# New orders of the engines' steps on the even cores, VectorE's code jump moved on the odd cores

### What does this kernel compute?

```python
x = x + mamba(layernorm(x))       # causal convolution, state scan over 1024 tokens, gate
x = x + ffn(layernorm(x))
x = x + attention(layernorm(x))   # reaches only the first 16 tokens of each batch; elsewhere its bias
x = x + ffn(layernorm(x))         # the same weights as before

# mamba, x of width 256 after its input product, 16 states:
xc = silu(conv_b + sum(xpad[:, k:k + T] * conv_w[:, k] for k in range(4)))
delta = softplus(delta_raw @ W_dt + b_dt)
h = exp(delta * A) * h + delta * B * xc            # one step per token
y = (sum over the states of h * C + D * xc) * silu(z) @ W_out

# ffn, weights w of -1, 0, 1, hidden width 512:
h = silu(tlin(x, w1)) * tlin(x, w2)
h = gelu(tlin(h, h1)); h = gelu(tlin(h, h2)); out = tlin(h, w3)
```

### Which lines change?

Even cores (`FIRST`): all four lists are in new orders, with the same steps except for two things. `C.wl0` is now VectorE's, behind `C.wh0`; GpSimd keeps `C.wl1` to `C.wl3`, and its memset `S.cut` now stands ahead of `C.wl3`. The products without a reader change from 24 early and 13 late ones (7, 4 and 2 at three places) to 6 early and 28 late ones at 16 places between the steps of A and B. Odd cores (`SECOND`): VectorE jumps to its far part after 23 steps (behind `P.blo`) instead of 28 (behind `M.blo`); 13 products without a reader instead of 3, at three places instead of one. The parts of the lists that the text speaks of:

```diff
@@ FIRST["pe"] @@
-A.C3 A.sum0 A.B4 S.fm0 N.dt1 N.dt0 A.C4 S.fv0 A.sum1 A.B5 A.C5 C.warm107 C.count A.B6 A.sum2 S.gp1 S.vp0 S.gp0 A.C6 S.vp1 A.sum3
-A.B7 A.C7 A.sum4 B.B0 C.warm104 B.C0 A.sum5 B.B1 S.gp3 S.gp2 A.sum6 B.C1 S.vp3 A.sum7 S.vp2 B.B2 B.C2 S.h0 B.B3 C.warm102 B.C3
+M.dt0 M.dt1 N.px0 N.px1 N.pz0 N.pz1 N.xp A.B0 A.C0 S.sum A.B1 A.C1 N.dt1 N.dt0 A.B2 A.sum0 A.C2 S.out C.count A.B3 C.warm101
+A.sum1 C.warm101 A.C3 S.fm0 C.warm101 A.B4 C.warm102 A.C4 S.fv0 A.sum2 C.warm101 A.B5 A.sum3 C.warm102 A.C5 C.warm101 A.B6
+C.warm101 S.gp0 A.C6 S.gp1 S.vp0 A.B7 S.vp1 A.sum4 C.warm102 A.C7 A.sum5 C.warm102 B.B0 S.gp2 S.vp2 B.C0 S.gp3 S.vp3 C.warm101
+B.B1 A.sum6 C.warm102 B.C1 A.sum7 B.B2 C.warm103 B.C2 C.warm104 B.sum0 C.warm101 B.B3 S.h0 C.warm103 B.C3 A.out B.B4 S.h3 B.C4
...
@@ FIRST["act"] @@
-S.exps M.ab1 M.ab0 M.re1 M.se M.re0 M.sl N.sx1 C.rest2 C.rest3 N.sx0 N.sz1 A.dec0 A.cc0 A.dec1 A.dec2 N.sz0 A.cc1 A.dec3 A.cc2
-A.cc3 A.dec5 A.dec4 N.re1 S.fs0 N.re0 N.ab0 S.fl0 N.ab1 S.fr0 A.cc4 N.se N.sl A.dec7 A.cc5 A.dec6 S.si0 A.cc6 S.si1 A.cc7 B.dec0
-B.dec1 B.cc0 B.dec2 B.cc1 S.si3 S.si2 B.dec3 B.dec4 B.cc2 S.gt1 S.ge1 S.ge0 S.gt0 B.cc3 B.dec5 S.ge2 S.ge3 B.cc4 S.gt3 S.gt2
+S.exps M.re0 M.ab0 M.re1 M.ab1 M.se M.sl C.rest2 N.sx0 C.rest3 N.sx1 N.sz0 N.sz1 A.dec0 A.dec2 A.cc0 A.dec1 A.dec3 A.cc1 N.re1
+N.re0 N.ab1 N.ab0 N.se N.sl A.cc2 A.dec4 A.dec5 A.cc3 S.fs0 A.cc4 S.fl0 S.fr0 A.dec6 A.dec7 A.cc5 A.cc6 S.si0 S.si1 B.dec1 A.cc7
+B.dec0 S.si2 B.cc0 B.dec2 B.cc1 S.si3 B.dec3 B.dec4 B.cc2 S.gt1 S.gt0 S.ge1 S.ge0 B.cc3 B.dec5 S.gt3 S.ge3 B.cc4 S.gt2 S.ge2
...
-B.ge5 B.gt7 B.ge6 B.gt5 B.gt6 B.ge7 A.si5 A.si4 A.si7 A.si6 B.gg6 B.gg5 B.gg4 A.ge4 A.gt5 A.ge5 A.gt4 A.gt6 B.gg7 A.ge7 A.ge6
+B.gt5 B.ge5 B.ge6 B.gt6 B.gt7 B.ge7 A.si5 A.si4 B.gg5 A.si6 A.si7 B.gg7 B.gg6 B.gg4 A.ge4 A.gt4 A.gt5 A.ge5 A.gt6 A.gt7 A.ge6
...
@@ FIRST["dve"] @@
-C.pick C.aneg C.conv S.norm C.wh0 S.bhi S.bdr S.blo M.norm C.wh1 S.re1 S.re0 S.dl S.dx C.wh2 S.sd0 C.wh3 S.sd1 S.su1 M.bdr M.bhi
-M.blo S.su0 S.ss0 S.ss1 M.dl S.sg1 S.sg0 M.dx N.bhi A.u0 C.some A.scan0 S.y1 A.u1 A.keep0 S.y0 A.scan1 S.yz A.keep1 A.u2 N.blo
-A.scan2 S.res A.keep2 A.u3 N.bdr A.scan3 A.u4 A.keep3 A.scan4 S.fn0 A.u5 A.keep4 S.fh0 A.scan5 S.fx0 C.known A.u6 N.dl A.keep5
+C.pick C.conv C.aneg S.norm C.wh0 C.wl0 S.bhi S.blo S.bdr C.wh1 S.re0 S.re1 M.norm C.wh2 S.dl S.dx S.sd1 S.sd0 S.su0 M.bdr S.su1
+M.bhi M.blo C.wh3 S.ss1 S.ss0 M.dl S.sg0 S.sg1 M.dx N.bhi A.u0 A.scan0 A.keep0 C.some N.blo N.bdr S.y1 A.u1 S.y0 A.scan1 S.yz
+A.keep1 A.u2 A.scan2 S.res A.keep2 A.u3 A.scan3 A.keep3 A.u4 A.scan4 S.fn0 A.u5 A.keep4 S.fh0 A.scan5 S.fx0 C.known A.u6 A.keep5
...
@@ FIRST["pool"] @@
-S.pad C.wl0 M.hist C.wl1 C.wl3 C.wl2 S.cut A.g0 A.g1 A.pa0 A.g2 A.pa2 A.g3 T.bd1 A.g4 A.pa4 A.g5 A.g6 A.pa6 T.qpad A.g7 B.g0
-B.pa0 B.g1 B.g2 B.g3 B.pa2 B.g4 A.ob T.cgroup B.g5 T.bd2 B.pa4 B.g6 B.pa6 B.g7 T.bd0 T.kblk B.ob T.vblk1 T.vblk0
+S.pad M.hist T.qpad T.bd1 T.bd2 T.bd0 C.wl1 C.wl2 T.cgroup S.cut C.wl3 A.g0 A.pa0 A.g1 A.g2 A.pa2 A.g3 A.g4 A.pa4 A.g5 A.g6
+A.pa6 A.g7 B.g0 B.pa0 B.g1 B.g2 A.ob B.g3 B.pa2 B.g4 B.pa4 B.g5 B.g6 B.pa6 B.g7 B.ob T.kblk T.vblk0 T.vblk1
@@ SECOND["pe"] @@
-C.warm103 B.sum A.sum C.count B.out A.out B.fm0 A.fm0 B.fv0 A.fv0 B.vp0 B.gp0 B.gp1 B.vp1 A.gp1 A.vp1 A.gp0 A.vp0 B.vp2 B.vp3
+C.warm106 B.sum A.sum C.count C.warm103 B.out A.out B.fm0 A.fm0 B.fv0 A.fv0 C.warm104 B.vp0 B.gp0 B.gp1 B.vp1 A.gp1 A.vp1 A.gp0
...
-NEAR = {"pe": 27, "act": 24, "dve": 28, "pool": 10}
+NEAR = {"pe": 27, "act": 24, "dve": 23, "pool": 10}
```

More of the change, by code:

```diff
@@ L60 @@
     "pe": """
-C.warm6 S.cent C.taps S.var C.warm1 S.px1 S.px0 S.pz1 M.cent S.pz0 S.xp M.var S.dt1 S.dt0 S.B M.px1 M.px0 M.pz1 C.warm4 M.pz0
-C.warm2 M.xp C.warm6 M.dt1 M.dt0 C.warm1 C.warm4 N.px1 S.C N.px0 N.pz1 N.xp A.B0 A.C0 S.sum A.B1 N.pz0 A.C1 A.B2 S.out A.C2 A.B3
-A.C3 A.sum0 A.B4 S.fm0 N.dt1 N.dt0 A.C4 S.fv0 A.sum1 A.B5 A.C5 C.warm107 C.count A.B6 A.sum2 S.gp1 S.vp0 S.gp0 A.C6 S.vp1 A.sum3
-A.B7 A.C7 A.sum4 B.B0 C.warm104 B.C0 A.sum5 B.B1 S.gp3 S.gp2 A.sum6 B.C1 S.vp3 A.sum7 S.vp2 B.B2 B.C2 S.h0 B.B3 C.warm102 B.C3
@@ L65 @@
[L65 to L68, removed]
@@ L69 @@
-B.fv1 A.dn0 T.pt2 B.gp5 T.diff B.vp5 B.gp4 B.vp4 T.att2 B.vp7 T.ow B.gp7 B.vp6 B.gp6 A.fm1 A.fv1 B.h4 B.h7 B.h6 A.gp5 A.vp4
-A.vp5 A.gp4 B.hh4 B.hh7 A.vp7 A.gp7 A.gp6 A.vp6 B.hh6 A.h4 A.h7 A.h6 B.dn1 A.hh4 A.hh6 A.hh7 A.dn1
+C.taps C.warm2 S.cent S.var M.cent S.px1 S.px0 S.pz1 S.pz0 S.xp M.var C.warm4 S.dt0 S.dt1 S.B M.px1 M.px0 M.pz1 M.pz0 M.xp S.C
+M.dt0 M.dt1 N.px0 N.px1 N.pz0 N.pz1 N.xp A.B0 A.C0 S.sum A.B1 A.C1 N.dt1 N.dt0 A.B2 A.sum0 A.C2 S.out C.count A.B3 C.warm101
+A.sum1 C.warm101 A.C3 S.fm0 C.warm101 A.B4 C.warm102 A.C4 S.fv0 A.sum2 C.warm101 A.B5 A.sum3 C.warm102 A.C5 C.warm101 A.B6
@@ new lines @@
+C.warm101 S.gp0 A.C6 S.gp1 S.vp0 A.B7 S.vp1 A.sum4 C.warm102 A.C7 A.sum5 C.warm102 B.B0 S.gp2 S.vp2 B.C0 S.gp3 S.vp3 C.warm101
+B.B1 A.sum6 C.warm102 B.C1 A.sum7 B.B2 C.warm103 B.C2 C.warm104 B.sum0 C.warm101 B.B3 S.h0 C.warm103 B.C3 A.out B.B4 S.h3 B.C4
+S.h2 B.sum1 B.B5 B.C5 A.fm0 B.sum2 B.B6 S.hh0 B.sum3 B.C6 S.hh2 B.B7 S.hh3 A.fv0 S.dn0 B.sum4 T.co B.C7 T.vo B.sum5 T.ci T.vi
+B.sum6 B.sum7 A.gp1 A.vp1 T.q T.v T.k A.vp0 A.gp0 T.kk T.vv A.vp3 A.gp3 A.gp2 A.vp2 T.ck B.out T.vk B.fm0 T.vit B.fv0 T.qq0
@@ L71 @@
+T.rep T.cq0 T.vq0 B.gp1 B.gp0 B.vp0 B.vp1 T.logit0 A.h0 T.pt0 B.vp3 B.gp3 B.vp2 B.gp2 T.att0 A.h2 T.qq1 A.h3 T.cq1 T.vq1 B.h0
+B.h3 T.logit1 B.h2 A.hh0 A.hh2 B.hh0 B.hh3 T.pt1 A.hh3 T.att1 B.hh2 T.qq2 T.cq2 B.dn0 T.vq2 B.fm1 T.logit2 B.fv1 A.dn0 T.pt2
+T.att2 T.diff B.vp5 B.gp4 B.gp5 B.vp4 T.ow B.gp7 B.vp7 B.vp6 B.gp6 A.fm1 A.fv1 B.h4 A.gp5 B.h6 B.h7 A.gp4 A.vp5 A.vp4 B.hh4
+A.gp6 A.vp6 B.hh6 A.gp7 A.vp7 B.hh7 A.h4 A.h6 A.h7 B.dn1 A.hh4 A.hh7 A.hh6 A.dn1
 """,
     "act": """
-C.aexp S.sq S.ln S.rs S.sx1 S.sx0 S.sz1 M.sq S.sz0 M.ln M.rs S.ab1 S.ab0 S.se S.sl C.rest0 M.sx1 M.sx0 C.rest1 M.sz1 M.sz0
@@ L74 @@
-S.exps M.ab1 M.ab0 M.re1 M.se M.re0 M.sl N.sx1 C.rest2 C.rest3 N.sx0 N.sz1 A.dec0 A.cc0 A.dec1 A.dec2 N.sz0 A.cc1 A.dec3 A.cc2
-A.cc3 A.dec5 A.dec4 N.re1 S.fs0 N.re0 N.ab0 S.fl0 N.ab1 S.fr0 A.cc4 N.se N.sl A.dec7 A.cc5 A.dec6 S.si0 A.cc6 S.si1 A.cc7 B.dec0
-B.dec1 B.cc0 B.dec2 B.cc1 S.si3 S.si2 B.dec3 B.dec4 B.cc2 S.gt1 S.ge1 S.ge0 S.gt0 B.cc3 B.dec5 S.ge2 S.ge3 B.cc4 S.gt3 S.gt2
-B.dec6 B.cc5 B.dec7 S.gg1 S.gg0 B.cc6 S.gg2 A.fs0 S.gg3 A.fl0 T.sqo B.cc7 A.fr0 T.lno T.rso T.sqi T.lni T.rsi A.si1 A.si0 A.si3
@@ L78 @@
-A.si2 T.sqk T.lnk T.rsk B.fs0 B.fl0 B.fr0 T.sqq0 T.lnq0 T.rsq0 B.si0 B.si1 T.exp0 A.ge0 A.gt1 A.gt0 A.ge1 B.si2 B.si3 A.ge2
-A.gt2 T.sqq1 T.lnq1 T.rsq1 A.ge3 B.ge0 B.gt1 B.gt0 A.gt3 B.ge1 B.gt2 B.ge3 B.ge2 B.gt3 T.exp1 B.gg3 B.gg2 A.gg1 A.gg0 B.gg1
-B.gg0 A.gg2 A.gg3 T.sqq2 T.lnq2 T.rsq2 T.abs B.fs1 T.exp2 B.fl1 B.fr1 B.si5 B.si4 B.si7 B.si6 A.fs1 A.fl1 A.fr1 B.gt4 B.ge4
-B.ge5 B.gt7 B.ge6 B.gt5 B.gt6 B.ge7 A.si5 A.si4 A.si7 A.si6 B.gg6 B.gg5 B.gg4 A.ge4 A.gt5 A.ge5 A.gt4 A.gt6 B.gg7 A.ge7 A.ge6
@@ L82 @@
-A.gt7 A.gg5 A.gg4 A.gg6 A.gg7
+C.aexp S.sq S.ln S.rs M.sq S.sx1 S.sx0 S.sz1 S.sz0 M.ln M.rs S.ab0 S.ab1 S.se S.sl C.rest0 C.rest1 M.sx1 M.sx0 M.sz1 M.sz0
+S.exps M.re0 M.ab0 M.re1 M.ab1 M.se M.sl C.rest2 N.sx0 C.rest3 N.sx1 N.sz0 N.sz1 A.dec0 A.dec2 A.cc0 A.dec1 A.dec3 A.cc1 N.re1
+N.re0 N.ab1 N.ab0 N.se N.sl A.cc2 A.dec4 A.dec5 A.cc3 S.fs0 A.cc4 S.fl0 S.fr0 A.dec6 A.dec7 A.cc5 A.cc6 S.si0 S.si1 B.dec1 A.cc7
+B.dec0 S.si2 B.cc0 B.dec2 B.cc1 S.si3 B.dec3 B.dec4 B.cc2 S.gt1 S.gt0 S.ge1 S.ge0 B.cc3 B.dec5 S.gt3 S.ge3 B.cc4 S.gt2 S.ge2
@@ new lines @@
+B.dec7 B.cc5 A.fs0 B.dec6 S.gg0 S.gg1 B.cc6 S.gg2 S.gg3 A.fl0 A.fr0 T.sqo B.cc7 T.lno T.rso T.sqi T.lni T.rsi A.si1 A.si0 A.si3
+A.si2 T.sqk T.lnk T.rsk B.fs0 B.fl0 B.fr0 T.sqq0 T.lnq0 T.rsq0 B.si0 B.si1 T.exp0 A.ge0 A.gt0 A.gt1 A.ge1 B.si3 B.si2 A.ge2
+T.sqq1 A.gt2 A.gt3 A.ge3 T.lnq1 T.rsq1 B.gt0 B.ge0 B.gt1 B.ge1 B.gt3 B.ge3 B.gt2 A.gg0 B.ge2 A.gg1 T.exp1 A.gg2 B.gg0 B.gg1
+A.gg3 B.gg3 T.abs B.gg2 T.sqq2 T.lnq2 T.rsq2 B.fs1 T.exp2 B.fl1 B.fr1 B.si5 B.si4 B.si7 B.si6 A.fs1 A.fl1 A.fr1 B.ge4 B.gt4
@@ L83 @@
+B.gt5 B.ge5 B.ge6 B.gt6 B.gt7 B.ge7 A.si5 A.si4 B.gg5 A.si6 A.si7 B.gg7 B.gg6 B.gg4 A.ge4 A.gt4 A.gt5 A.ge5 A.gt6 A.gt7 A.ge6
+A.ge7 A.gg5 A.gg4 A.gg7 A.gg6
 """,
     "dve": """
-C.pick C.aneg C.conv S.norm C.wh0 S.bhi S.bdr S.blo M.norm C.wh1 S.re1 S.re0 S.dl S.dx C.wh2 S.sd0 C.wh3 S.sd1 S.su1 M.bdr M.bhi
-M.blo S.su0 S.ss0 S.ss1 M.dl S.sg1 S.sg0 M.dx N.bhi A.u0 C.some A.scan0 S.y1 A.u1 A.keep0 S.y0 A.scan1 S.yz A.keep1 A.u2 N.blo
-A.scan2 S.res A.keep2 A.u3 N.bdr A.scan3 A.u4 A.keep3 A.scan4 S.fn0 A.u5 A.keep4 S.fh0 A.scan5 S.fx0 C.known A.u6 N.dl A.keep5
@@ L88 @@
[L88 to L95, removed]
@@ L96 @@
-A.lo6 A.lo7 A.ll4 A.ll5 A.ll6 B.fres1 A.ll7 A.fres1
+C.pick C.conv C.aneg S.norm C.wh0 C.wl0 S.bhi S.blo S.bdr C.wh1 S.re0 S.re1 M.norm C.wh2 S.dl S.dx S.sd1 S.sd0 S.su0 M.bdr S.su1
+M.bhi M.blo C.wh3 S.ss1 S.ss0 M.dl S.sg0 S.sg1 M.dx N.bhi A.u0 A.scan0 A.keep0 C.some N.blo N.bdr S.y1 A.u1 S.y0 A.scan1 S.yz
```

(19 more changed lines are left out.)

### What does the profiler show before the change?

How to read it: one execution, slowest core, us unless ns; L and a number is a source line. 1 busy time by engine, 2 the same in 40 slices (tenths; PEclk the granted TensorE clock), 3 DMA queues, 4 the chain that set the end, 5 groups by cost and what they waited for, 6 DMA issues and landing times. The chain is left out here.

```text
span 195.3 us, 2916 instructions; the slowest of 8 cores (190.5 to 195.3 us)
## 1 busy us (share of the span) xinstructions
PE 167.2 (86%) x943; PEld 132.7 (68%) x943; DVE 135.4 (69%) x302; ACT 142.9 (73%) x278; POOL 69.5 (36%) x50
## 2 busy tenths in 40 slices
PE   4999999969359988696979999887889997889992
PEld 4667887949337565355856846665869966689991
DVE  0040599599999699999999987767546228947320
ACT  2043959999929965959999655659999665797850
POOL 1006239300685476985578982190000000000000
PEclk9999789999955699797599999999999999999999
DMA  4789400000000000000000000000000000000001
GB/s 89 166 242 308 153 2 0 3 0 0 0 0 0 3 0 0 3 2 0 0 3 0 0 0 0 5 0 0 5 0 0 3 0 0 0 0 5 0 27 39
DMA packets 1977, 5.17 MB, mean 27 GB/s; under 512 B 227, under 2 KB 867, under 8 KB 1956
## 3 DMA queue, kind: packets, MB, share of 16 engines
...
q10 hardware_dynamic: 290, 0.16, 0.4%
...
## 5 line engine op out<-in xcount | busy, mean ns | idle before, releaser
L583 POOL TENSOR_TENSOR U<-U,cs 128x1024 f32<-128x1024 f32 x16 | 38.3, 2392 | 30.8 <-DVE carried L1116 22.3
L665 ACT ACT_TABLE_LOAD x36 | 46.2, 1283 | 3.5 <-DMA role_sb<-role 2.8
L1406 PE MATMUL PS<-front_rounded,pick 96*128 96x256 f32 x64 | 21.5, 428 | 8.7 <-DVE U L1057 4.0
L1406 PE MATMUL PS<-U,M 128*128 128x512 f32 x48 | 28.1, 702 | 0.0
L767 ACT ACTIVATE A<-front,a_neg 128x256 f32<-128x256 f32 x64 | 26.8, 497 | 0.1
L1406 PEld LDWEIGHTS PS<-front_rounded,pick 96*128 96x128 f32 x64 | 12.8, 230 | 17.8 <-issue 17.5
L1406 PE MATMUL PS<-fa,WH 128*128 128x256 f32 x160 | 22.9, 290 | 2.0 <-DVE fa L1197 1.3
L1406 PE MATMUL PS<-fb,WH 128*128 128x256 f32 x160 | 21.9, 285 | 1.9 <-DVE fb L1181 0.8
L1406 PEld LDWEIGHTS PS<-fa,WH 128*128 128x128 f32 x160 | 20.1, 189 | 3.6 <-DVE fa L1197 1.8
L1038 DVE TENSOR_TENSOR PS<-front,PS 128x512 f32<-128x512 f32 x32 | 20.7, 692 | 2.4 <-PE PS L1406 2.1
L1406 PEld LDWEIGHTS PS<-fb,WH 128*128 128x128 f32 x160 | 19.5, 189 | 3.1 <-DVE fb L1197 1.2
...
## 6 DMA issues: line engine op xcount, KB each, us to landing
...
```

What stands on the lines that cost most here:

```text
L583: ended(pool.tensor_tensor(u, u, c, ALU.mult), h)
L665: act.preload_act_table_set({"ln": "natural_log_exp_and_others", "silu": "silu_and_others", "gelu": "gelu_and_others"}[name])
L1406: return te.matmul(out, w, x, start=start, stop=stop, **kw)
```

### How long did it take before?

| | us |
|---|---|
| median of 3 executions | 197.4 (196.64 to 200.08) |
| profiled execution, its time | 197.06 |
| its span, slowest core (core 4) | 195.3 |
| spans of the even cores | 194.8, 193.7, 195.3, 192.5 |
| spans of the odd cores | 192.5, 190.5, 191.7, 192.1 |
| core 4 busy: TensorE / ScalarE / VectorE / GpSimd | 167.2 / 142.9 / 135.4 / 69.5 |

### Did it help?

| | before | changed |
|---|---|---|
| median of four executions each, us | 197.7 (196.6 to 200.1) | 207.3 (204.4 to 210.0) |
| spans of the even cores, profiled execution | 194.8, 193.7, 195.3, 192.5 | 202.6, 208.2, 206.7, 207.3 |
| spans of the odd cores, profiled execution | 192.5, 190.5, 191.7, 192.1 | 189.8, 190.3, 192.9, 188.1 |

A forecast was written before the change was run, and what follows sets the result against it. The prediction took the even cores to set the time, with VectorE nearly always busy from about 25 to 110 us. It summed 197.4 - 2.2 + 1.3 - 0.7 = 195.8 us, between 193.2 and 198.6 us.

The forecast's parts named there:

- VectorE no longer waits 2.25 us for the memset: Even cores, before the short piece's first scan: GpSimd's memset moves ahead of its last low part; 2.2 us off the path.
- The low part that VectorE takes over: Even cores' front: the low part moved from GpSimd fits into VectorE's idle 4.5 us before 19.11 us.
- Fifteen more products without a reader: Even cores, between the scans: added TensorE products lie in waits for VectorE; nothing counted (14 of them took 1.73 us).
- Two more table loads: ScalarE near the end: a gelu between two pairs of silu adds two loads of 1.28 us; one counted, 1.3 us.
- The rest of the new orders: Even cores, all remaining reordering of the lists: put at 0.7 us gained.
- The odd cores' changes: Odd cores: changes act in idle time; expected near 192 us, which caps the gain at 3.3 us of 197.4.
- The strongest way to the other side: Even cores: both loads on the chain, added products delay B and C by a microsecond or more, memset wait returns; about 199 us.

### Why was the prediction wrong?

It forecast 195.8 us (193.2 to 198.6) with a chance of 0.12 for slower by over 2%. The time is 207.3 us, 3.9% slower.

**The main cause.** The new orders on the even cores let instructions of VectorE whose operands all lie in SBUF run beside GpSimd's element-wise products, and VectorE then stands still until the product ends; in the tail they also put table loads of ScalarE on the path. Two parts of the change, each made alone in the kernel before, show it. Moving only GpSimd's bias step of half A ahead of the product of the fourth pair of half B (with VectorE's addition of it to match) made the kernel 1.1% slower (1.003 to 1.019): two subtractions of 128x64 elements took 3.10 us instead of 0.34 on every even core, and the even cores' mean span grew by 3.1 us. Taking over only the tail's new orders made it 2.6% slower (1.019 to 1.033), 5.4 us in the even cores' mean span: a cast behind the step that releases GpSimd took 2.05 us instead of 0.28, and a gelu put between two pairs of silu brought two more table loads of 1.28 us into the last stage (these two are read from the trace of that kernel and were not tried apart). Summed, the two singles are 3.7%, near the 3.9% measured, but that they add up is not shown: with front and tail as before, the middle alone cost 7.1 us, and giving the old tail back to a kernel with the new middle returned 2.7 us, not 5.4.

What else goes with the loss, without an experiment that separates it, is TensorE's granted clock. Behind half B's last scan it was 1.00 from 120 to 190 us on every even core of the kernel before. With GpSimd's bias step moved, the same steps in the same order took 76.5 us there on the core whose clock stayed at 1.00, and 77.5 to 78.2 on the three where it fell to 0.83 between 130 and 140 or between 140 and 150 us; that stage gave about 0.9 of the 3.1 us, and the one with the blocked subtractions 2.3. In the profiled execution of the kernel with front and tail as before 1.8 us of the loss lie behind the last scan, and 5.7 in the stage of A and B: 2.7 of these are the two subtractions, about 1.9 longer waits of VectorE for TensorE and ScalarE, and about 1.1 are open. Of the tail's 5.4 us the cast and the table loads account for 3.0 on every even core; the rest is open.

Step by step:

- *VectorE no longer waits 2.25 us for the memset ahead of the short piece's scans, so 2.2 us are gained.* This is the step that failed in the front. The wait fell to 0.36 us, but the scans took 6.99 us instead of 4.47 beside GpSimd's subtraction of 2.9 us, which used to be over before they began. With the memset alone moved in the kernel before, the ratio was 0.995 (0.989 to 1.002) and the even cores' mean span fell by 0.4 us. Even with the scans back at 4.47 us in the changed kernel nothing was gained (206.1 us): VectorE next waits 2.12 us for TensorE ahead of half A, whose sixteen products took 6.57 us where the same ones took 3.86 before. A wait's length was taken for its price, without asking what it kept apart and what ends last behind it.
- *The low part that VectorE takes over fits into its idle 4.5 us.* Right: it took 1.49 us, and the cast that followed at 19.11 us stands at 17.23.
- *Fifteen more products without a reader cost nothing.* Not contradicted. With 13 late ones, placed as in the kernel before, the changed kernel took 213.2 us instead of about 207, but seven of them then stood in one place and held up VectorE by 2.74 us there, where it had no wait. Taking the others away gave nothing back; whether the spread products help was not tried apart.
- *Two more table loads of 1.28 us near the end, one counted, 1.3 us.* The mechanism was right; the term measured 1.9 us (from the third softmax to the last addition 32.7 instead of 30.8 us, with only the tail exchanged). The Trainium skill, page "ScalarE: Activation LUTs", section "What ACT_TABLE_LOAD costs", gives about 1283 ns for a load whatever the set; the profile's mean is 1283 ns too.
- *The rest of the new orders gains 0.7 us.* This is the step that cost the forecast its direction. No row stood behind it. The rest of the orders costs: 3.1 us by one step of GpSimd, made alone in the kernel before, and about 1.4 us by one cast on every even core, with more that isn't named.
- *The odd cores' changes act in idle time, near 192 us.* The time is right: 191 us in the mean, never the slowest. What each of their changes did was not looked at.
- *The strongest way to the other side: both loads on the chain, and the products in the way, 199 us.* The loads came and the products didn't cost, and the wait for the memset came back inside the scans; but VectorE blocked beside GpSimd at two further places, and a lower clock behind half B, weren't among the reasons.

Rivals: the new front alone is not the loss (with the old front the changed kernel took 206.6 us, although half A began at 42.2 to 45.0 us as before, because A and B then took 77.1 us instead of 75.1), but what it costs within the whole is open. The added products are not the loss either, as far as taking most of them away gave nothing back.
